# A graph kernel on one core: its opening is written anew (layout of x, first loads, seven constant products, a third chunk in quarter pieces)

## The chip, the cores and the metric

The kernel runs on one core of a Trainium2 chip. The metric is the device time of one execution in microseconds. Three executions of the kernel before gave 769.02, 769.07 and 769.9 us; the median is 769.07 us. One further execution was recorded by the hardware profiler, and all rows below come from it.

## The reference

Two graph layers over 4096 nodes with 256 features each, all in float32. `adj` is a 4096 x 4096 matrix, and nothing is left out for its zeros.

```python
def reference(x, adj, L0_gnn_W, L0_gnn_b, L1_gnn_W, L1_gnn_b):
    def _L0_gnn_ref(input, adj, W, b):
        h = jnp.einsum('ni,oi->no', input, W) + b
        return adj @ h
    def _L1_gnn_ref(x, adj, W, b):
        deg = adj.sum(axis=1)
        dis = (deg + EPS) ** (-0.5)
        a_norm = dis[:, None] * adj * dis[None, :]
        return (a_norm @ x) @ W.T + b
    x = _layernorm(x + _L0_gnn_ref(x, adj, L0_gnn_W, L0_gnn_b), axis=-1)
    x = _layernorm(x + _L1_gnn_ref(x, adj, L1_gnn_W, L1_gnn_b), axis=-1)
    return x
```

## The kernel before, in words

The output is made in 16 row steps: 8 groups of 512 output rows (`g` = 0 to 7) in layer 0, and the same 8 again (`g` = 8 to 15) in layer 1. The sum over the 4096 input nodes of one step is cut into 8 chunks (`k` = 0 to 7) of 512 nodes, and a chunk into 4 quarter pieces (`j`) of 128 nodes. A chunk of `adj` is 1 MB and goes to one of 4 slots of `raw`; a piece of it is 256 KB. What belongs to one chunk of `x` in `rows` is 512 KB.

Float32 products are made of three products of a shorter type: every operand is split into a rounded part (`hi`) and what is left (`lo`), and TensorE (PE) adds hi·hi, lo·hi and hi·lo into `gathered`. ScalarE (ACT) rounds: `adj_hi` and `feat_hi`. VectorE (DVE) subtracts: `adj_lo` and `feat_lo`. `adj_hi` and `adj_lo` have 2 slots each. A chunk is 24 products of 512 columns on PE (line 543 in all cases): first 8 of `feat_lo` with `adj_hi` (line 555), then 16 that alternate `feat_hi`·`adj_hi` and `feat_hi`·`adj_lo` (lines 560 and 561). The 16 wait for `adj_lo` of the whole chunk.

In step 0 the features must be loaded and split as well, so ACT and DVE do more per chunk than later: DVE makes `feat_lo` (`split_x`, line 475), `adj_lo` (`split_chunk`, line 337) and, for the row sums of `adj`, one addition of a raw chunk into `deg_acc` (`add_degrees`, line 346). There are 7 such additions for a step (numbered 1 to 7 here; number 1 adds chunks 0 and 1). A raw slot may be loaded anew when its chunk has been added: SyncE (SP), which issues all loads in program order, waits for the count `deg_added` ahead of the loads of chunk 4 and later ones.

The opening of step 0 (lines 189 to 199 on SP, 273 to 287 on ACT, 460 to 490 on DVE, 613 to 627 on PE) treats the first two chunks (`EARLY = 2`) in eight quarter pieces: SP issues for each piece a load of 128 KB of `x` and one of 256 KB of `adj`; ACT waits for both and rounds both; DVE subtracts both; PE makes 6 products. Chunks 2 to 7 are whole: load, round and subtract at once.

At the border of two steps PE makes chunk 0 of the next step first, then multiplies the gathered sum by the weights (`finish`, line 593; it waits for `gath_hi` from ACT and `gath_lo` from DVE), then reduces the folded row sums (`degrees`, line 581; it waits for `deg_part` from DVE).

Of the kernel before, what the change touches and what calls it, by code (L numbers as in the profile page):

```python
# [27 lines left out]
P = 128  # L28
# [13 lines left out]
EARLY = 2  # L42
assert EARLY == SPLIT and CH % RAW == 0 and CH % SPLIT == 0 and IB == JB

# [6 lines left out]
def graph_layers(nc, x, adj_t, w_t, biases, out):  # L51


    x_v = x.rearrange("(k j p) f -> k p j f", p=P, j=JB)
    out_v = out.rearrange("(r b p) f -> r p b f", p=P, b=IB)

    with ExitStack() as ctx:
# [41 lines left out]
        x_loaded = [sem(f"x_loaded{k}") for k in range(EARLY, CH)]  # L99
# [12 lines left out]

        piece_hi_ready = sem("piece_hi_ready")
# [42 lines left out]
        with nc.Block() as block:  # L156

            @block.sync
            def _(sp):
# [28 lines left out]

                for q in range(EARLY * JB):
                    k, j = divmod(q, JB)  # L190
                    sp.dma_start(rows[:, q, :], x_v[k, :, j, :]).then_inc(piece_loaded[q], 16)  # L191
                    sp.dma_start(half(raw, k, j, WIDE), adj_t[0, k, :, j, :]).then_inc(piece_loaded[q], 16)  # L192
                for k in range(EARLY, CH):
                    sp.dma_start(rows[:, k * JB:(k + 1) * JB, :], x_v[k]).then_inc(x_loaded[k - EARLY], 16)  # L194
                    if k >= RAW:
                        sp.wait_ge(deg_added, max(k - RAW, 1))
                    load_chunk(0, 0, k)
                    if k == 5:
                        sp.dma_start(w_raw, w_t.rearrange("l p h o -> p l (h o)")).then_inc(w_loaded, 16)
                        sp.dma_start(bias[:, :, :], biases.partition_broadcast(P)).then_inc(bias_loaded, 16)  # L200
# [19 lines left out]
            def _(act):  # L220
# [51 lines left out]

                for q in range(EARLY * JB):
                    k, j = divmod(q, JB)
                    act.wait_ge(piece_loaded[q], 32)
                    feat = nc.scalar.copy(feat_hi[:, q, :], rows[:, q, :])
                    adjacency = nc.scalar.copy(half(adj_hi, k, j, WIDE), half(raw, k, j, WIDE))  # L277
                    if j < JB - 1:
                        adjacency.then_inc(piece_hi_ready, 1)
                    else:  # L280
                        feat.then_inc(feat_hi_ready, 1)
                        adjacency.then_inc(hi_ready, 1)
                for k in range(EARLY, CH):
                    act.wait_ge(x_loaded[k - EARLY], 16)
# [51 lines left out]
            def _(dve):  # L336
# [83 lines left out]
                def row(g, layer, features=False):  # L420
# [3 lines left out]
                    for k in range(CH):  # L424
# [7 lines left out]
                        if k == 0:  # L432
                            if degrees:
                                add_degrees(g - 1, CH - 1)
                            split_gathered(g - 1)
# [19 lines left out]

                nc.vector.memset(ones[:, :], 1.0)
                nc.vector.memset(eps[:, 0:1], LN_EPS)
                nc.vector.memset(eps[:, 1:2], DEG_EPS).then_inc(constants_ready, 1)

                for q in range(EARLY * JB):  # L460
                    k, j = divmod(q, JB)
                    piece_ready(dve, piece_hi_ready, hi_ready, q)
                    feat = nc.vector.tensor_tensor(feat_lo[:, q, :], rows[:, q, :], feat_hi[:, q, :].bitcast(F32),
                                                   ALU.subtract)
                    adjacency = nc.vector.tensor_tensor(half(adj_lo, k, j, WIDE), half(raw, k, j, WIDE),
                                                        half(adj_hi, k, j, WIDE).bitcast(F32), ALU.subtract)
# [72 lines left out]
            def _(pe):  # L539
# [72 lines left out]

                for q in range(EARLY * JB):
# [68 lines left out]
```

## Time and profile before

| | |
|---|---|
| span of the profiled execution (first to last instruction) | 766.4 us |
| time, median of three | 769.07 us |
| what lies around the span, from these two | 2.7 us |
| PE busy | 752.9 us, 98% of the span |
| DVE busy | 551.3 us, 72% |
| ACT busy | 323.9 us, 42% |
| share of the chain that ended last held by PE | 96% |
| PE's first product starts at | 6.52 us |

The chain that ended last is the sequence of instructions, followed back from the end, of which each started as soon as the one before it allowed. A busy PE in these rows overlaps its own next instruction, so the distance between two starts is the cost of a product, not its shown duration. The time of the profiled execution itself was not recorded beside its span; the median of the three others is used for it.

### The profile page before, as it was taken

How to read it: one execution, taken by the hardware profiler on the slowest of the kernel's cores; microseconds unless marked ns; L12 is line 12 of the kernel's file. 1: busy time of each engine (PE TensorE's matmuls, PEld its weight loads, DVE VectorE, ACT ScalarE, POOL GpSimd, SP SyncE). 2: the span in 40 equal slices, each digit the busy share in tenths (PEclk: the TensorE clock that was granted, in tenths of full speed). 3: DMA queues.
4: the chain of work that ended last, by engine and by line, in shares of the span. 5: the costliest groups of instructions: out<-in, count | busy, mean ns of one | idle time of the engine just before them, and what ended most of it. 6: DMA issues, size and time to landing. Idle time of an engine off the chain costs nothing.

```text
span 766.4 us, 9398 instructions
## 1 busy us (share of the span) xinstructions
PE 752.9 (98%) x3520; PEld 631.1 (82%) x3520; DVE 551.3 (72%) x576; ACT 323.9 (42%) x292; POOL 0.2 (0%) x4
## 2 busy tenths in 40 slices
PE   6999999999999999999999999999999999999996
PEld 5788888888888888888888888888888888888885
DVE  6998988888898888988998563645546456464554
ACT  5643425325344253442567443343432434434352
POOL 0000000000000000000000000000000000000000
PEclk9999999999999999999999999999999999999999
DMA  8953635636355353644664556475464654546420
GB/s 308 388 175 157 220 110 220 218 112 219 115 223 209 133 205 125 230 182 155 212 236 171 206 172 200 166 236 181 161 236 164 208 203 167 192 179 228 165 82 28
DMA packets 28324, 143.68 MB, mean 187 GB/s; under 512 B 2576, under 2 KB 10768, under 8 KB 12176
## 3 DMA queue, kind: packets, MB, share of 16 engines
q1 hardware_dynamic: 28304, 143.40, 52.7%
q8 instruction: 14, 0.23, 0.1%
q14 instruction: 6, 0.05, 0.0%
HBM read 139.20 MB, written 4.19 MB: 187 GB/s over the span
## 4 chain that ended last, share of the span: by engine, by line
PE 96%; DMA 1%; SPq 1%; DVE 1%; ACT 1%; issue 0%; DVEq 0%
PE gathered L543 89%; PE lin L569 6%; DMA raw<-adj_t 1%; PE deg L589 1%; SPq L192 0%; SPq L191 0%; DVE adj_lo L342 0%; ACT adj_hi L229 0%; DVE summed L520 0%; ACT done L331 0%; DVE stats L525 0%; PE gathered L569 0%; DVE mean_var L531 0%; ACT root L325 0%; SPq L194 0%
## 5 line engine op out<-in xcount | busy, mean ns | idle before, releaser
L342 DVE TENSOR_TENSOR adj_lo<-raw,adj_hi 128x2048 fp32r<-128x2048 f32 x126 | 288.6, 2291 | 171.3 <-ACT adj_hi L229 170.2
L543 PE MATMUL gathered<-adj_hi,feat_hi 128*128 128x512 f32 x1024 | 398.3, 390 | 6.7 <-ACT adj_hi L277 6.5
L543 PE MATMUL gathered<-adj_lo,feat_hi 128*128 128x512 f32 x1024 | 397.5, 390 | 0.0
L229 ACT CAST adj_hi<-raw 128x2048 fp32r<-128x2048 f32 x126 | 241.0, 1913 | 315.6 <-PE gathered L543 289.4
L543 PE MATMUL gathered<-adj_hi,feat_lo 128*128 128x512 f32 x1024 | 256.8, 391 | 0.2 <-ACT adj_hi L229 0.2
L543 PEld LDWEIGHTS gathered<-adj_hi,feat_hi 128*128 128x128 f32 x1024 | 192.7, 188 | 47.2 <-ACT adj_hi L277 6.5
L543 PEld LDWEIGHTS gathered<-adj_lo,feat_hi 128*128 128x128 f32 x1024 | 192.5, 188 | 40.0
L543 PEld LDWEIGHTS gathered<-adj_hi,feat_lo 128*128 128x128 f32 x1024 | 191.6, 188 | 39.8 <-ACT adj_hi L229 0.6
L355 DVE TENSOR_TENSOR deg_acc<-deg_acc,raw 128x2048 f32<-128x2048 f32 x48 | 109.4, 2279 | 0.0
L236 ACT CAST gath_hi<-gathered 128x1024 fp32r (+1 forms) x15 | 15.2, 1017 | 58.6 <-PE gathered L543 58.6
L569 PE MATMUL lin<-w_hi,gath_hi 128*128 128x256 f32 x124 | 35.1, 283 | 0.1
L569 PE MATMUL lin<-w_hi,gath_lo 128*128 128x256 f32 x124 | 35.1, 283 | 0.0
L569 PE MATMUL lin<-w_lo,gath_hi 128*128 128x256 f32 x124 | 35.1, 283 | 0.0
L372 DVE TENSOR_TENSOR gath_lo<-gathered,gath_hi 128x1024 fp32r<-128x1024 f32 x15 | 18.4, 1224 | 22.5 <-ACT gath_hi L236 22.5
L569 PEld LDWEIGHTS lin<-w_hi,gath_hi 128*128 128x128 f32 x124 | 23.7, 191 | 0.9 <-issue 0.2
L569 PEld LDWEIGHTS lin<-w_lo,gath_hi 128*128 128x128 f32 x124 | 23.7, 191 | 0.6
L569 PEld LDWEIGHTS lin<-w_hi,gath_lo 128*128 128x128 f32 x124 | 23.7, 191 | 0.0
L399 DVE BATCH_NORM_STATS2 stats<-summed 128x6 f32<-128x256 f32 x60 | 22.4, 415 | 0.0
L351 DVE TENSOR_TENSOR deg_acc<-raw 128x2048 f32<-128x2048 f32 x8 | 18.2, 2276 | 0.0
L245 ACT ACTIVATE rows<-summed,shift,rstd 128x256 f32 (+1 forms) x32 | 16.6, 591 | 2.5 <-DVE shift L417 2.5
L245 ACT ACTIVATE done<-summed,shift,rstd 128x256 f32<-128x256 f32 x28 | 14.5, 592 | 0.0
L451 DVE SCALAR_TENSOR_TENSOR feat_lo<-rows,dis,feat_hi 128x256 fp32r<-128x256 f32 x32 | 13.3, 477 | 1.3 <-ACT feat_hi L302 1.3
(49 smaller groups left out, 166.3 us busy)
## 6 DMA issues: line engine op xcount, KB each, us to landing
raw<-adj_t SPq DMA_DIRECT2D x126, 1024.0 KB, 4.8
out<-done SPq DMA_DIRECT2D x7, 512.0 KB, 6.6
rows<-x SPq DMA_DIRECT2D x6, 512.0 KB, 9.3
raw<-adj_t SPq DMA_DIRECT2D x8, 256.0 KB, 4.8
rows<-x SPq DMA_DIRECT2D x8, 128.0 KB, 4.2
done<-w_t SPq DMA_DIRECT2D x1, 512.0 KB, 11.8
out<-done SPq DMA_DIRECT2D x4, 128.0 KB, 1.7
bias<-biases SPq DMA_DIRECT2D x1, 256.0 KB, 12.0
```

The source lines that it names most:

```text
L229: nc.scalar.copy(adj_hi[:, k % SPLIT, :], raw[:, k % RAW, :]).then_inc(hi_ready, 1)
L236: nc.scalar.copy(gath_hi[:, :], gathered[:, g % 2, :]).then_inc(gath_hi_ready, 1)
L245: last = nc.scalar.activation(into, summed[:, b, :], ACT.Identity, bias=shift[:, b:b + 1], scale=rstd[:, b:b + 1])
L342: nc.vector.tensor_tensor(adj_lo[:, k % SPLIT, :], raw[:, k % RAW, :], adj_hi[:, k % SPLIT, :].bitcast(F32), ALU.subtract).then_inc(lo_rea ...
L351: nc.vector.tensor_tensor(deg_acc[:, :], raw[:, 0, :], raw[:, 1, :], ALU.add).then_inc(deg_added, 1)
L355: nc.vector.tensor_tensor(deg_acc[:, :], deg_acc[:, :], raw[:, k % RAW, :], ALU.add).then_inc(deg_added, 1)
L372: nc.vector.tensor_tensor(gath_lo[:, :], gathered[:, g % 2, :], gath_hi[:, :].bitcast(F32), ALU.subtract).then_inc(gath_lo_ready, 1)
L399: nc.vector.bn_stats(stats[:, b, :], summed[:, b, :]).then_inc(row_stats, 1)
L451: last = nc.vector.scalar_tensor_tensor(feat_lo[:, j, :], rows[:, j, :], dis[:, j:j + 1], feat_hi[:, j, :].bitcast(F32), ALU.mult, ALU.sub ...
L543: return nc.tensor.matmul(half(gathered, parity, h, WIDE), half(feat, k * JB + j, h, P), half(adjacency, k % SPLIT, j, WIDE), start=start, ...
L569: last = nc.tensor.matmul(into, gath[:, columns], half(w, layer, h, F), start=(h == 0 and gath is gath_hi and w is w_hi), stop=(h == FH - ...
L589: last = nc.tensor.matmul(deg[:, b:b + 1], deg_part[:, b * P:(b + 1) * P], ones[:, :], start=True, stop=True)
```

## The change

- `x` is handed to the kernel with the 128 partitions outermost. A load of one chunk of `x` then has runs of 4 KB per partition where it had four runs of 1 KB.
- The loads of the first two quarter blocks of `x` (128 KB each) are issued by ACT, ahead of its table load. SP begins with the `adj` pieces 0 and 1, then one load of blocks 2 and 3 of `x`, pieces 2 and 3, and then for each chunk the whole `x` part ahead of its `adj` loads.
- `EARLY` is 3: chunk 2 also comes in four pieces, with its own waits for the slots of `adj_hi` and `adj_lo`.
- The first `feat_hi` block is rounded by DVE instead of ACT.
- DVE fills a part of `gath_lo` with ones, and PE makes seven 512-column products of it (into `lin`, which is overwritten later) ahead of its first real product.
- DVE's additions 5 and 6 of step 0 are made later: 5 after the last chunk, 6 and 7 in step 1, with `gath_lo` between them.

```diff
-EARLY = 2
+EARLY = 3
+WARM = 7
@@ SP
-                for q in range(EARLY * JB):
+                def load_piece(q):
                     k, j = divmod(q, JB)
-                    sp.dma_start(rows[:, q, :], x_v[k, :, j, :]).then_inc(piece_loaded[q], 16)
                     sp.dma_start(half(raw, k, j, WIDE), adj_t[0, k, :, j, :]).then_inc(piece_loaded[q], 16)
-                for k in range(EARLY, CH):
-                    sp.dma_start(rows[:, k * JB:(k + 1) * JB, :], x_v[k]).then_inc(x_loaded[k - EARLY], 16)
+                load_piece(0)
+                load_piece(1)
+                sp.dma_start(rows[:, 2:JB, :], x[:, 2:JB, :]).then_inc(x_loaded[0], 16)
+                load_piece(2)
+                load_piece(3)
+                for k in range(1, CH):
+                    blocks = slice(k * JB, (k + 1) * JB)
+                    sp.dma_start(rows[:, blocks, :], x[:, blocks, :]).then_inc(x_loaded[k], 16)
+                    if k < EARLY:
+                        for q in range(k * JB, (k + 1) * JB):
+                            load_piece(q)
+                        continue
                     if k >= RAW:
                         sp.wait_ge(deg_added, max(k - RAW, 1))
                     load_chunk(0, 0, k)
@@ ACT
+                for j in range(2):
+                    act.dma_start(rows[:, j, :], x[:, j, :]).then_inc(x_first_loaded[j], 16)
                 for q in range(EARLY * JB):
                     k, j = divmod(q, JB)
-                    act.wait_ge(piece_loaded[q], 32)
-                    feat = nc.scalar.copy(feat_hi[:, q, :], rows[:, q, :])
-                    adjacency = nc.scalar.copy(half(adj_hi, k, j, WIDE), half(raw, k, j, WIDE))
+                    if q > 0:
+                        if q < 2:
+                            act.wait_ge(x_first_loaded[q], 16)
+                        else:
+                            act.wait_ge(x_loaded[k], 16)
+                        feat = nc.scalar.copy(feat_hi[:, q, :], rows[:, q, :])
+                    act.wait_ge(piece_loaded[q], 16)
+                    if k >= SPLIT and j == 0:
+                        act.wait_ge(hi_used, k - SPLIT + 1)
+                        act.wait_ge(lo_ready, k - SPLIT + 1)
+                    adjacency = nc.scalar.copy(half(adj_hi, k % SPLIT, j, WIDE), half(raw, k, j, WIDE))
...
@@ DVE, opening and step 0
+                nc.vector.memset(gath_lo[:, 0:WIDE].bitcast(F32), 1.0).then_inc(warm_ready, 1)
...
+                dve.wait_ge(x_first_loaded[0], 16)
+                nc.vector.tensor_copy(feat_hi[:, 0, :], rows[:, 0, :]).then_inc(first_feat_ready, 1)
...
                 for k in range(EARLY, CH):
                     split_chunk(0, k)
-                    if k > EARLY:
+                    if k < CH - 2:
                         add_degrees(0, k - 1)
                     if k < CH - 1:
                         split_x(k + 1)
+                add_degrees(0, CH - 3)
                 split_w(0)
@@ DVE, row()
                         if k == 0:
+                            if same(g, 1):
+                                add_degrees(0, CH - 2)
+                                split_gathered(0)
                             if degrees:
                                 add_degrees(g - 1, CH - 1)
-                            split_gathered(g - 1)
+                            if not same(g, 1):
+                                split_gathered(g - 1)
@@ PE
+                pe.wait_ge(warm_ready, 1)
+                for _ in range(WARM):
+                    nc.tensor.matmul(lin[:, 0:2, :], gath_lo[:, 0:P], gath_lo[:, 0:WIDE], start=True, stop=True)
+                pe.wait_ge(first_feat_ready, 1)
@@ host
-        "x": np.ascontiguousarray(x), ...
+        "x": np.ascontiguousarray(np.asarray(x).reshape(N // P, P, F).transpose(1, 0, 2)), ...
```

SP's order of loads at the start, before (`rows<-x` are loads of x, `raw<-adj_t` loads of adj; 128x512 is a piece, 128x2048 a chunk):

```order
L191 DMA rows<-x 128x256
L192 DMA raw<-adj_t 128x512
L191 DMA rows<-x 128x256
L192 DMA raw<-adj_t 128x512
L194 DMA rows<-x 128x4x256
L161 DMA raw<-adj_t 128x2048
L194 DMA rows<-x 128x4x256
L161 DMA raw<-adj_t 128x2048
```

and the same place now:

```order
L194 DMA raw<-adj_t 128x512 x2
L198 DMA rows<-x 128x512
L194 DMA raw<-adj_t 128x512 x2
L203 DMA rows<-x 128x1024
L194 DMA raw<-adj_t 128x512 x4
L203 DMA rows<-x 128x1024
L194 DMA raw<-adj_t 128x512 x4
L203 DMA rows<-x 128x1024
L164 DMA raw<-adj_t 128x2048
```

The first list stands for its end only (six more pairs of the first kind lie in the middle); now the pieces come in fours behind the x of their chunk, and chunk 3 is the first that is loaded whole.

DVE behind the pieces, before (`deg_acc<-raw` is addition 1, `deg_acc<-deg_acc,raw` a later addition, 128x1024 `feat_lo` is `split_x`, 128x2048 `adj_lo` is a whole chunk; the first row is a part of piece 7, and the first whole chunk is chunk 2):

```order
L465 TENSOR_TENSOR adj_lo<-raw,adj_hi 128x512
L351 TENSOR_TENSOR deg_acc<-raw 128x2048
L479 TENSOR_TENSOR feat_lo<-rows,feat_hi 128x1024 [waits feat_hi_ready]
L342 TENSOR_TENSOR adj_lo<-raw,adj_hi 128x2048 [waits chunk_used,hi_ready]
L479 TENSOR_TENSOR feat_lo<-rows,feat_hi 128x1024 [waits feat_hi_ready]
L342 TENSOR_TENSOR adj_lo<-raw,adj_hi 128x2048 [waits chunk_used,hi_ready]
L355 TENSOR_TENSOR deg_acc<-deg_acc,raw 128x2048 [waits deg_added]
```

and now (the first row is a part of piece 11, and the first whole chunk is chunk 3):

```order
L501 TENSOR_TENSOR adj_lo<-raw,adj_hi 128x512
L374 TENSOR_TENSOR deg_acc<-raw 128x2048
L515 TENSOR_TENSOR feat_lo<-rows,feat_hi 128x1024 [waits feat_hi_ready]
L365 TENSOR_TENSOR adj_lo<-raw,adj_hi 128x2048 [waits chunk_used,hi_ready]
L378 TENSOR_TENSOR deg_acc<-deg_acc,raw 128x2048 [waits deg_added]
L515 TENSOR_TENSOR feat_lo<-rows,feat_hi 128x1024 [waits feat_hi_ready]
L365 TENSOR_TENSOR adj_lo<-raw,adj_hi 128x2048 [waits chunk_used,hi_ready]
```

Addition 1 stands behind four more pieces, and addition 2 right behind the first whole chunk.

DVE from chunk 7 of step 0 into step 1, before (`w_lo` is the split of the weights, `gath_lo` the split of the gathered sum, the last two rows fold the row sums):

```order
L342 TENSOR_TENSOR adj_lo<-raw,adj_hi 128x2048 [waits chunk_used,hi_ready]
L355 TENSOR_TENSOR deg_acc<-deg_acc,raw 128x2048 [waits deg_added]
L472 TENSOR_TENSOR w_lo<-done,w_hi 128x512 [waits w_hi_ready]
L342 TENSOR_TENSOR adj_lo<-raw,adj_hi 128x2048 [waits chunk_used,hi_ready,bias_loaded]
L355 TENSOR_TENSOR deg_acc<-deg_acc,raw 128x2048 [waits deg_added]
L372 TENSOR_TENSOR gath_lo<-gathered,gath_hi 128x1024 [waits gath_hi_ready]
L361 TENSOR_TENSOR deg_acc<-deg_acc 128x1024 [waits deg_added]
L366 TENSOR_TENSOR deg_part<-deg_acc 128x512 [waits deg_folded]
```

and now:

```order
L365 TENSOR_TENSOR adj_lo<-raw,adj_hi 128x2048 [waits chunk_used,hi_ready]
L378 TENSOR_TENSOR deg_acc<-deg_acc,raw 128x2048 [waits deg_added]
L508 TENSOR_TENSOR w_lo<-done,w_hi 128x512 [waits w_hi_ready]
L365 TENSOR_TENSOR adj_lo<-raw,adj_hi 128x2048 [waits chunk_used,hi_ready,bias_loaded]
L378 TENSOR_TENSOR deg_acc<-deg_acc,raw 128x2048 [waits deg_added]
L395 TENSOR_TENSOR gath_lo<-gathered,gath_hi 128x1024 [waits gath_hi_ready]
L378 TENSOR_TENSOR deg_acc<-deg_acc,raw 128x2048 [waits deg_added]
L384 TENSOR_TENSOR deg_acc<-deg_acc 128x1024 [waits deg_added]
L389 TENSOR_TENSOR deg_part<-deg_acc 128x512 [waits deg_folded]
```

The additions of these rows are 6 and 7 before, and 5, 6 and 7 now; one of them has come in between `gath_lo` and the folds.

## Rows read from the trace of the kernel before

**Rows 1.** The page, busy us, share of the span and instructions

```profile
PE 752.9 (98%) x3520; PEld 631.1 (82%) x3520; DVE 551.3 (72%) x576; ACT 323.9 (42%) x292; POOL 0.2 (0%) x4
```

**Rows 2.** The chain that ended last, start us, length us, what

```profile
8.78 8.82 DMA raw<-adj_t
...
17.63 1.92 ACT adj_hi L229
...
19.57 2.30 DVE adj_lo L342
...
21.92 36.60 PE gathered L543 x160
...
62.18 43.67 PE gathered L543 x192
```

**Rows 3.** Timeline of the opening, start us, us, engine, line, operation

```profile
0.74 0.39 SPq L191 DMA_DIRECT2D rows<-x  x1
...
1.20 0.42 SPq L192 DMA_DIRECT2D raw<-adj_t  x1
...
5.54 0.40 ACT L276 CAST feat_hi<-rows 128x256 fp32r<-128x256 f32 x1 [3.53 <-DMA raw<-adj_t]
5.85 0.61 ACT L277 CAST adj_hi<-raw 128x512 fp32r<-128x512 f32 x1
...
6.52 1.22 PE L543 MATMUL gathered<-adj_hi,feat_hi 128*128 128x512 f32 x2 [6.52 <-ACT adj_hi L277]
...
10.10 0.69 PE L543 MATMUL gathered<-adj_hi,feat_lo 128*128 128x512 f32 x2
```

**Rows 4.** Windows, last three columns: granted PE clock, DMA share, GB/s

```profile
3.00:4.00 1.00, 0.00 (x0) 0.00 (x0) 0.00 (x0) 0.00 (x0) 0.00 (x0) 1.00 0.90 102
...
20.00:21.00 1.00, 1.00 (x6) 0.82 (x5) 1.00 (x1) 0.48 (x1) 0.00 (x0) 1.00 0.99 353
...
30.50:31.50 1.00, 1.00 (x6) 0.84 (x5) 1.00 (x2) 0.32 (x1) 0.00 (x0) 1.00 1.14 379
```

**Rows 5.** Timeline from piece 7 to the start of chunk 4

```profile
14.47 0.43 DVE L463 TENSOR_TENSOR feat_lo<-rows,feat_hi 128x256 fp32r<-128x256 f32 x1
...
15.42 2.29 DVE L351 TENSOR_TENSOR deg_acc<-raw 128x2048 f32<-128x2048 f32 x1
...
17.73 0.33 SPq L161 DMA_DIRECT2D raw<-adj_t  x1
...
21.60 1.91 ACT L229 CAST adj_hi<-raw 128x2048 fp32r<-128x2048 f32 x1 [1.11 <-DMA raw<-adj_t]
...
23.54 2.29 DVE L342 TENSOR_TENSOR adj_lo<-raw,adj_hi 128x2048 fp32r<-128x2048 f32 x1 [0.54 <-ACT adj_hi L229]
...
25.72 1.98 PE L543 MATMUL gathered<-adj_hi,feat_lo 128*128 128x512 f32 x8
25.74 1.92 ACT L229 CAST adj_hi<-raw 128x2048 fp32r<-128x2048 f32 x1 [1.28 <-DMA raw<-adj_t]
...
29.08 2.28 DVE L342 TENSOR_TENSOR adj_lo<-raw,adj_hi 128x2048 fp32r<-128x2048 f32 x1
...
31.16 1.98 PE L543 MATMUL gathered<-adj_hi,feat_lo 128*128 128x512 f32 x8
```

**Rows 6.** The page, DMA issues: count, size each, median us to landing

```profile
raw<-adj_t SPq DMA_DIRECT2D x126, 1024.0 KB, 4.8
```

**Rows 7.** Timeline at the border of steps 0 and 1

```profile
47.58 1.92 ACT L229 CAST adj_hi<-raw 128x2048 fp32r<-128x2048 f32 x1 [3.61 <-PE gathered L543]
...
53.12 1.02 ACT L236 CAST gath_hi<-gathered 128x1024 fp32r<-128x1024 f32 x1 [3.61 <-PE gathered L543]
...
57.49 0.69 DVE L366 TENSOR_TENSOR deg_part<-deg_acc 128x512 f32<-128x512 f32 x1
...
61.23 0.95 PE L589 MATMUL deg<-ones,deg_part 128*128 128x1 f32 x8
62.05 2.09 PE L543 MATMUL gathered<-adj_hi,feat_lo 128*128 128x512 f32 x8
```

More of the change, by code:

```diff
@@ L41 @@
 DEG_EPS = 1e-8
-EARLY = 2
-assert EARLY == SPLIT and CH % RAW == 0 and CH % SPLIT == 0 and IB == JB
+EARLY = 3
+WARM = 7
+assert SPLIT <= EARLY < RAW and CH % RAW == 0 and CH % SPLIT == 0 and IB == JB
 def same(g, n):
@@ L51, in graph_layers @@
 def graph_layers(nc, x, adj_t, w_t, biases, out):
-    x_v = x.rearrange("(k j p) f -> k p j f", p=P, j=JB)
     out_v = out.rearrange("(r b p) f -> r p b f", p=P, b=IB)
@@ L98, in graph_layers @@
         raw_loaded = [sem(f"raw_loaded{s}") for s in range(RAW)]
-        x_loaded = [sem(f"x_loaded{k}") for k in range(EARLY, CH)]
+        x_loaded = [sem(f"x_loaded{k}") for k in range(CH)]
+        x_first_loaded = [sem(f"x_first_loaded{j}") for j in range(2)]
         piece_loaded = [sem(f"piece_loaded{q}") for q in range(EARLY * JB)]
@@ L110, in graph_layers @@
         feat_lo_ready = sem("feat_lo_ready")
+        warm_ready = sem("warm_ready")
+        first_feat_ready = sem("first_feat_ready")
         piece_hi_ready = sem("piece_hi_ready")
@@ L283, in _ @@
                 for k in range(EARLY, CH):
-                    act.wait_ge(x_loaded[k - EARLY], 16)
+                    act.wait_ge(x_loaded[k], 16)
                     blocks = slice(k * JB, (k + 1) * JB)
@@ L458, in _ @@
                 nc.vector.memset(eps[:, 1:2], DEG_EPS).then_inc(constants_ready, 1)
+                dve.wait_ge(x_first_loaded[0], 16)
+                nc.vector.tensor_copy(feat_hi[:, 0, :], rows[:, 0, :]).then_inc(first_feat_ready, 1)
+                dve.wait_ge(first_feat_ready, 1)
                 for q in range(EARLY * JB):
                     k, j = divmod(q, JB)
-                    piece_ready(dve, piece_hi_ready, hi_ready, q)
+                    if q > 0:
+                        piece_ready(dve, piece_hi_ready, hi_ready, q)
                     feat = nc.vector.tensor_tensor(feat_lo[:, q, :], rows[:, q, :], feat_hi[:, q, :].bitcast(F32),
                                                    ALU.subtract)
-                    adjacency = nc.vector.tensor_tensor(half(adj_lo, k, j, WIDE), half(raw, k, j, WIDE),
-                                                        half(adj_hi, k, j, WIDE).bitcast(F32), ALU.subtract)
+                    if q == 0:
+                        piece_ready(dve, piece_hi_ready, hi_ready, q)
+                    if k >= SPLIT and j == 0:
+                        dve.wait_ge(chunk_used, k - SPLIT + 1)
+                    adjacency = nc.vector.tensor_tensor(half(adj_lo, k % SPLIT, j, WIDE), half(raw, k, j, WIDE),
+                                                        half(adj_hi, k % SPLIT, j, WIDE).bitcast(F32), ALU.subtract)
                     feat.then_inc(piece_feat_lo_ready if j < JB - 1 else feat_lo_ready, 1)
@@ L671 @@
     arrays = {
-        "x": np.ascontiguousarray(x), "adj_t": adj_t, "w_t": w_t,
+        "x": np.ascontiguousarray(np.asarray(x).reshape(N // P, P, F).transpose(1, 0, 2)), "adj_t": adj_t, "w_t": w_t,
         "biases": np.stack([np.asarray(L0_gnn_b), np.asarray(L1_gnn_b)]),
```

## The prediction

> **What bounds the kernel now.** I read the busy shares first: PE is busy 98% of the span and DVE, the next, 72% [rows 1]. Then the chain that ended last: from 21.92 us on it is PE without a gap, 160 products in 36.60 us and then 192 in 43.67 us, which is 0.2275 us a product [rows 2]. So the change can win or lose only in how much PE has done when it begins to run without a break, and whether other engines then keep ahead of it; every us there is a us at the end, because the 96% of the chain that is PE stays as it is. In the chain, what stands ahead of 21.92 is the landing of chunk 2 at 17.60 (8.78 + 8.82), ACT's rounding of it to 19.55, and DVE's subtraction to 21.87 [rows 2]. The opening's timeline gives the rest: the first product starts at 6.52, and its first eight products take 3.58 us, to 10.10, where 8 x 0.2275 is 1.82 [rows 3]; the window that shows the granted clock reads 1.00 there as everywhere, but 0.45 us for 512 columns is the pace of 1.2 GHz, and 0.2275 that of 2.4. Before it PE had done nothing.
>
> **What PE could gain.** Step 0 and the first chunk of step 1 are 216 products; from 6.52 they would end at 55.65 at full pace, and end at 58.52 (21.92 + 36.60). So 2.87 us are lost behind the start: 1.76 to the clock and 1.1 to the waits for chunk 2. Beside that the start itself can move.
>
> **Part 1, start and clock.** SP issues the first `adj` piece at 0.74 instead of 1.20. ACT's round began 4.34 after that issue, at 5.54, with the `x` block first; now the `adj` piece goes first (its own 0.65 to PE was 5.85 to 6.52) [rows 3]. So PE's first real product comes at 0.74 + 4.34 + 0.67 = 5.75. The bounds: 3.5 if the first transfer now lands in about 2 us, 6.5 if the second queue gives nothing. The seven constant products need DVE's fill of 512 columns, which no row shows: between nothing and the 0.69 of its 512-column fold [rows 7]; I take 0.5, near that row. They start about 1.4, at the slow pace of 0.45 end about 4.5, and write a bank that is not read before step 1, so they delay nothing. ACT's two load issues (0.4 to 0.5 each by SP's) come out of the 3.53 us that it waited for the first landing [rows 3]. Whether PE is at full pace at 5.75 is open after a gap of a us: it wants chunk 3 at 5.75 + 72 x 0.2275 = 22.1 if so, and at 23.9 if it must first spend the 3.58 us of before.
> The Trainium skill (TensorE: Matmul & The Clock Gate, section What's actually happening) says that the throttled state is the default and that activity releases it, which the 3.58 us agree with; by that rule the seven products give PE back up to those 1.76 us, and without it nothing; the sum moves by 0.1 us between the two, because part 2 ends later than either.
>
> **Part 2, the landing of chunk 3.** Chunk 3 is now the first whole chunk, as chunk 2 was. The bytes ahead of its landing are the same as before, 6 MB, in nearly the same order, and the engines that move them are already full [rows 4]. Chunk 3 was there at 21.60 less 0.03 [rows 5]. What changes is the length of the runs. A chunk's `x` and `adj` (1573 KB) came 3.97 us apart (17.63 and 21.60) [rows 2, 5]. In 1 KB runs a window moves 353 GB/s, in the 2 KB runs of the weights 379 [rows 4]; 524 KB of `x` at 353 take 1.49 us, which leaves 2.48 us for `adj`, 422 GB/s in 8 KB runs. Runs of 4 KB are in no row: between 379 and 422, I take 400, so 1.31 us. Three chunks of `x` (1 to 3) save 0.18 each, 0.54; blocks 2 and 3 in 2 KB runs 0.05; chunk 2 in 2 KB pieces costs 2.77 - 2.48 = 0.29. Sum: 0.3 earlier, landing 21.27. The bounds: 0.65 earlier again with 422 for `x`, the 0.46 of the earlier issue and 1.3 us if the slow first transfers (102 GB/s from 3 to 4 us [rows 4]) are gone: 19.2; later if the pieces run at 353 too and the 0.46 is lost to the second queue: 22.3.
> From the landing on the path is that of before: ACT starts at 21.30, DVE 1.94 later (21.60 to 23.54) at 23.24, PE has `adj_lo` 2.35 after that (19.57 to 21.92) at 25.59, and the 16 products take 3.80 (21.92 to 25.72) [rows 2, 5]. PE's own wish, 22.1 + 8 x 0.2275 = 23.9, is earlier (25.7 with the slow clock, about the same). Chunk 4 starts at 25.59 + 3.80 = 29.4, against 31.16 [rows 5]: **1.76 us earlier**. PE's early start and clock thus end in a wait of about 1.0 us for chunk 3's `adj_hi` and 0.5 for its `adj_lo`.
> The Trainium skill (DMA: Bandwidth & Descriptors, section Issuing engines are not separate DMA queues) says that loads from several issuing engines share the same 16 engines and save only issue time. The DMA share of 0.99 agrees [rows 4]; by that rule the second queue is worth nothing behind the first us, by its opposite the landing goes towards 19.2.
>
> **Part 3, does the rest keep ahead?** DVE's period for a chunk, `feat_lo` + `adj_lo` + an addition, is 5.54 (23.54 to 29.08), PE's 24 x 0.2275 = 5.46 [rows 5, 2]. Chunk 4's `adj_lo` ends 5.54 + 2.35 after 23.24, at 31.13; PE wants it at 29.4 + 1.82 = 31.2. Chunks 5 and 6 lose 0.08 each: a stall of 0.1 in all, which I leave in the range. From chunk 6 on there is no addition between, so DVE gains 2.2.
> Addition 1 now stands behind 12 pieces. Piece 11 lands 3.8 ahead of chunk 3, at 17.5; 0.65 on ACT and 0.95 on DVE (14.47 to 15.42) make 19.1, the addition (15.42 and its 2.29) ends 21.4, and SP issues chunk 4 then, not at 17.73 [rows 5, 3]. At the median landing of 4.8 us [rows 6] it lies there at 26.2 and is rounded at 28.1, ahead of 29.4. This wait holds SP's queue: the loads of chunk 5 follow and land 3.97 later, at 30.2, rounded at 32.1 against PE's 34.9; the weights and the rest have more.
> At the border everything of PE comes 1.76 earlier. DVE: chunk 6 done at 42.2, chunk 7 at 45.5, addition 5 47.7, weights 48.3, chunk 0 50.5 (its `adj_hi` from 47.58 - 1.76), addition 6 52.7, `gath_lo` 53.9 (ACT's `gath_hi` 53.12 + 1.02 - 1.76 = 52.4), addition 7 56.1, folds 58.0; PE wants `gath_lo` at 56.6 and `deg_part` at 61.23 - 1.76 = 59.5 [rows 7]. The old end of `deg_part` was 58.2. Nothing is late, with 1.5 us to spare.
>
> **The sum.** Span 766.4 - 1.8 = 764.6; with the 2.7 around it, 767.3, that is the median 769.07 less 1.76.
>
> **The rivals.**
> *Transfers come sooner.* The second queue and the longer runs shorten the slow start, and chunk 3 lands between 19.2 and 20.5. For it: the engines moved 102 GB/s at 3 to 4 us with a share of 0.90, so something other than bytes held them [rows 4]. Against it: the same first touch remains. `adj_lo` of chunk 3 is then there at 23.5 to 24.8 and chunk 4 starts 27.3 to 28.6: 2.5 to 3.9 us faster, 765.2 to 766.6.
> *The gain is hidden.* Quarter pieces of chunk 2 move slower than its whole load, the early start is eaten by the wait for chunk 3, and the landing is at 21.9 or later: 0 to 1.1 us, 768.0 to 769.1. For it: PE's early start changes nothing that a landing of 21.9 decides.
> *Slower: chunk 4 comes late.* Its issue goes from 17.73 to 21.4. Before, its landing took 8.0 us (ACT at 25.74 [rows 5]), with the queue full. PE loses from the point where it lands later than 31.16 - 1.94 = 29.2, 7.8 us after the issue. If loads wait 11 us, ACT rounds at 32.4, chunk 4 starts at 34.4 and the kernel is 3.2 us slower, 772.3. Against it: chunk 3 has landed by then and only `x` of chunk 4 lies ahead.
> *The clock isn't raised by constant products.* Then PE wants chunk 3 at 23.9, as above: 0.1 us more, inside the forecast.
>
> **How the numbers follow.** Forecast, landing 20.5 to 21.9, gain 1.1 to 2.5: 0.50. Sooner: 0.28. Hidden: 0.18. Slower: 0.04. A measurement here tells 0.2%, 1.54 us, from no change. Two thirds of the forecast's range lie beyond that: faster 0.33 + 0.28 = 0.61; same 0.17 + 0.18 = 0.35; slower 0.04. The range, 765.8 to 768.5, leaves out the far end of the sooner case (gains over 3.3) and gains under 0.6, some 0.2 together.
>
> **What would show it.** In the changed profile: seven products before 5 us, the first real one near 5.75; the first piece's products 0.23 or 0.45 apart; PE idle about 1.0 us at chunk 3 for `adj_hi` and then 0.5 for `adj_lo`; chunk 3 rounded from 21.3; chunk 4's products from 29.4; no PE wait from there to the border; SP's issue of chunk 4 near 21.4. The prediction is wrong if chunk 3 lands outside 20.5 to 21.9, if PE waits for a later chunk, or if the 192 products of a later step take another time than 43.67 us.

## The result, and the profile after

| | us, median (lowest to highest) | ratio to before, 95% |
|---|---|---|
| before | 769.07 (768.58 to 769.90) | |
| after | 766.46 (766.02 to 767.18) | 0.997 (0.9959 to 0.998) |

Each kernel ran five times; the three times of before that are given above are among its five. The kernel is faster by 0.3%, 2.6 us by the medians, and by the interval between 1.5 and 3.2. The profiled execution of the changed kernel is the longest of the five, 767.18 with a span of 765.4, so 1.78 us lie around the span; the five spans have a median of 764.7.

The page of the changed kernel, span, busy us, share and count, answers to [rows 1]:

```profile
span 765.4 us, 9423 instructions
PE 756.3 (99%) x3527; PEld 633.7 (83%) x3527; DVE 552.4 (72%) x584; ACT 324.1 (42%) x297; POOL 0.2 (0%) x4
```

PE is busy 3.4 us longer than before, and 3.35 of it are the constant products. The share says nothing of the gain; what does is the chain that ended last (start us, us, what), which answers to [rows 2]:

```profile
0.74 4.27 DMA raw<-adj_t
...
5.04 0.63 ACT adj_hi L300
...
5.80 36.87 PE gathered L580 x152
...
42.71 14.81 PE gathered L580 x64
57.52 2.87 PE lin L606 x24
```

Before, the landing of chunk 2, ACT and DVE stood in the chain to 21.92. Now it is PE from the first piece on, with one break at 42.7. Step 0's closing products start at 57.52 instead of 58.52 (21.92 + 36.60), and the span is shorter by the same 1.0 us. That this record gives 1.0 and the medians 2.6 has two causes: the record of before is one of its shorter executions (its span is 766.4; the spans measured since have a median of 767.0), and that of after is its longest.

The opening's timeline (start us, us, engine, line, operation, idle before), PE only, answers to [rows 3]:

```profile
1.46 3.35 PE L652 MATMUL lin<-gath_lo 128*128 128x512 f32 x7 [1.46 <-DVE gath_lo L483]
5.80 1.19 PE L580 MATMUL gathered<-adj_hi,feat_hi 128*128 128x512 f32 x2 [0.99 <-ACT adj_hi L300]
...
9.35 1.05 PE L580 MATMUL gathered<-adj_hi,feat_lo 128*128 128x512 f32 x2
10.21 0.73 PE L580 MATMUL gathered<-adj_lo,feat_hi 128*128 128x512 f32 x2
```

The seven constant products end at 4.8, PE is idle for 0.99 us, and the real products then run 0.43 us apart, the pace of 1.2 GHz, until about 10.35. The chunks (timeline again, ACT, DVE, SP's queue and PE) answer to [rows 5]:

```profile
20.95 1.92 ACT L242 CAST adj_hi<-raw 128x2048 fp32r<-128x2048 f32 x1 [1.45 <-DMA raw<-adj_t]
...
21.87 0.33 SPq L164 DMA_DIRECT2D raw<-adj_t  x1
...
22.90 2.29 DVE L365 TENSOR_TENSOR adj_lo<-raw,adj_hi 128x2048 fp32r<-128x2048 f32 x1
...
24.38 1.98 PE L580 MATMUL gathered<-adj_hi,feat_lo 128*128 128x512 f32 x8
...
26.70 1.91 ACT L242 CAST adj_hi<-raw 128x2048 fp32r<-128x2048 f32 x1 [2.89 <-DMA raw<-adj_t]
...
27.42 0.33 SPq L164 DMA_DIRECT2D raw<-adj_t  x1
...
38.41 1.92 ACT L242 CAST adj_hi<-raw 128x2048 fp32r<-128x2048 f32 x1 [1.45 <-DMA raw<-adj_t]
...
40.36 2.29 DVE L365 TENSOR_TENSOR adj_lo<-raw,adj_hi 128x2048 fp32r<-128x2048 f32 x1 [0.55 <-ACT adj_hi L242]
...
42.71 0.19 PEld L580 LDWEIGHTS gathered<-adj_hi,feat_hi 128*128 128x128 f32 x1 [0.46 <-DVE adj_lo L365]
```

Read from the top: chunk 3 is rounded from 20.95, and PE, slow at first, comes to it at 24.38, without a wait. SP issues chunk 4 at 21.87, behind addition 1. Chunk 6, issued by SP at 27.42, is rounded from 38.41 only, 11 us later. The weight load for the last 16 of its 24 products waits for DVE, and the chunk takes 5.78 us to the start of the next (40.70 to 46.48) where the others take 5.44: 0.34 lost. The windows (busy us of PE, PEld, DVE, ACT, POOL; granted PE clock, DMA share, GB/s) show the opening and the time of SP's wait:

```profile
5.50:11.00 5.50, 5.20 (x13) 4.15 (x14) 4.04 (x9) 3.83 (x10) 0.00 (x0) 1.00 1.04 389
21.00:22.00 1.00, 1.00 (x6) 0.84 (x5) 1.00 (x2) 1.00 (x1) 0.00 (x0) 1.00 0.06 25
22.00:23.00 1.00, 1.00 (x6) 0.83 (x5) 1.00 (x2) 1.00 (x2) 0.00 (x0) 1.00 0.74 90
23.00:24.00 1.00, 1.00 (x6) 0.82 (x5) 1.00 (x1) 0.81 (x1) 0.00 (x0) 1.00 0.46 106
```

The transfers run at 389 GB/s in the opening, and then the 16 DMA engines stand almost idle from 21 to 22 us: everything is landed, and SP is held. The clock column reads 1.00 through the slow stretch too, so the pace has to be read from the starts.

### The profile page after: what moved, and what is told of

It reads as the page before. It is cut to its first block, busy times and chain, and to the rows that moved or that the text cites. A ratio compares the mean times of both kernels' runs of the same rounds, so it can differ in the third digit from the quotient of the medians.

```text
span 765.4 us, 9423 instructions
## 1 busy us (share of the span) xinstructions
PE 756.3 (99%) x3527; PEld 633.7 (83%) x3527; DVE 552.4 (72%) x584; ACT 324.1 (42%) x297; POOL 0.2 (0%) x4
## 4 chain that ended last, share of the span: by engine, by line
PE 98%; DMA 1%; DVE 0%; ACT 0%; issue 0%; DVEq 0%
PE gathered L580 92%; PE lin L606 6%; PE deg L626 1%; DMA raw<-adj_t 1%; DVE summed L557 0%; ACT done L354 0%; DVE stats L562 0%; PE gathered L606 0%; ACT adj_hi L300 0%; DVE mean_var L568 0%; ACT root L348 0%; DVE rstd L565 0%; DVEq L556 0%; DVE shift L571 0%
```

## The experiments

The expectations name the theories by letters and say in words what each holds. The theory after the result: the longer runs of `x` are what brings the bytes sooner, and two limits in a row then hold PE, the slow products at the start and the load that SP issues late. Rivals: the gain is the constant products' or the second queue's; or it is in the additions that were moved. Medians below; each ratio is to before, run in the same set on the same chip. The medians of before in these sets are 769.07, 768.75, 768.71 and 768.83, so a difference of less than 0.4 us between kernels of different sets says little.

**No constant products.**
```diff
-WARM = 7
+WARM = 0
```


> The changed kernel without the seven constant products (0 instead of 7). In the profile of the changed kernel PE ran at the slow pace until 10.35 us although the seven products had run from 1.46 to 4.5. Theory A (the seven products are too few to raise the clock; the gain comes from the earlier start and the loads): the time stays within 0.4 us of 766.5, and PE's first real products are slow for 3.4 to 4.6 us from 5.8 on. Theory B (in most executions the seven products do raise the clock early, and the profiled one was unlucky): the time rises by 0.7 to 1.8 us, to 767.2 to 768.3.

766.70, 0.9975 (0.9965 to 0.9985): 0.24 more than after, which its interval does not tell from nothing. That is theory A's time, but the slow stretch is 6.4 us long and not 3.4 to 4.6. PE of this kernel at the end of its slow stretch:

```profile
10.98 1.04 PE L580 MATMUL gathered<-adj_hi,feat_hi 128*128 128x512 f32 x2
11.84 0.66 PE L580 MATMUL gathered<-adj_hi,feat_lo 128*128 128x512 f32 x2
```

14 products are slow, to about 12.1 instead of 10.35, and no wait is left anywhere up to the border. The seven products thus went with a stretch that ends 1.8 us sooner, but gave back little of it: chunk 4 starts 0.68 later here (30.50 and 29.82), and at the border 0.34 are left (57.86 and 57.52), as the record of after loses 0.34 at chunk 6. Nor is that difference surely theirs: before, without any, had slow products to about 10.3.

**Constant products up to the first piece.**
```diff
-WARM = 7
+WARM = 11
```


> The changed kernel with 11 constant products instead of 7, so that PE has no gap between them and its first real product at 5.8 us. Both theories expect real products at full pace from about 6 us. Theory A1 (PE's slow stretch sets the end): chunk 4 starts 0.8 us earlier than its 29.82, no new wait, the time falls by 0.8 to 2.0 us, to 764.5 to 765.7. Theory A2 (the late load of chunk 4, issued at 21.87 behind addition 1, delays the loads of chunks 4 to 6 and PE waits for chunk 6 whatever its clock): PE waits 1.0 us or more ahead of chunk 6's second part, and the time falls by less than 0.4 us.

766.53, 0.997 (0.996 to 0.9981), as after. The gap before the real products is gone and they run at full pace from 7.1, three us sooner, yet the median stays. (Between the two records, the shortest of this kernel and the longest of after, chunk 4 starts 1.36 us earlier and the span is 0.9 shorter.) The chain of this kernel says where a part goes:

```profile
24.04 2.30 DVE deg_acc L378
...
26.36 11.12 DMA raw<-adj_t
...
37.50 1.93 ACT adj_hi L242
...
39.45 2.30 DVE adj_lo L365
...
41.80 14.82 PE gathered L580 x64
```

PE comes to chunk 6 earlier and finds it late: addition 2 (DVE, 24.04) frees its buffer, the load takes 11.1 us, and rounding and subtraction follow. Chunks 5 and 6 take 11.68 us together (33.90 to 45.58) instead of 10.88, so 0.8 are lost there: theory A2's time, with a shorter wait than its 1.0.

**Addition 1 behind piece 7, so that SP is not held.**
```diff
                     if q == 2 * JB - 1:
+                        add_degrees(0, 1)
...
-                add_degrees(0, 1)
```


> The changed kernel with DVE's addition 1 right behind piece 7 instead of behind piece 11, so that SP may issue chunk 4's load at about 17.1 us instead of 21.87, and the DMA engines no longer stand idle from 21 to 23 us. Theory A2 (late load of chunk 4): chunk 6 is rounded 1.5 to 2.5 us earlier, PE's wait of 0.34 us there goes, the time falls by 0.3 to 0.8 us. Theory A1 (PE's slow stretch): the same wait goes, but PE is as slow as before up to 10 us: the time falls by 0.3 at the most. Both: DVE's pieces 8 to 11 come 2 us later, still ahead of PE.

766.42, 0.9969 (0.9957 to 0.9981), again as after. SP issues chunk 4 at 17.03 instead of 21.87, chunk 6 is rounded from 34.87, and PE waits for nothing; but it is slow until 9.75. SP and ACT in its timeline:

```profile
17.03 0.33 SPq L164 DMA_DIRECT2D raw<-adj_t  x1
...
34.87 1.92 ACT L242 CAST adj_hi<-raw 128x2048 fp32r<-128x2048 f32 x1 [1.98 <-PE gathered L581]
```

**Both.**
```diff
-WARM = 7
+WARM = 11
...
                     if q == 2 * JB - 1:
+                        add_degrees(0, 1)
...
-                add_degrees(0, 1)
```


> Both edits: 11 constant products, and addition 1 behind piece 7. If the slow stretch and the late load are two limits that lie one behind the other, neither edit alone gives much and both together give 1.0 to 2.0 us: 764.5 to 765.5, with chunk 4 from 29.0 us (bound by the landing of chunk 3 at 20.9 plus its rounding and subtraction) and no wait at chunk 6. If only the clock matters, this is the same as 11 products alone within 0.3 us; if only the load matters, the same as the early addition alone.

765.63 (765.48 to 766.03), 0.996 (0.9947 to 0.9974), 0.83 less than after, a little short of the 1.0 to 2.0 that were expected of both. Its chain:

```profile
1.46 4.82 PE lin L653 x11
6.28 49.71 PE gathered L581 x216
```

216 products in 49.71 us are 0.230 each, where 0.2275 would be full pace. The rest is DVE: chunks 4 to 6 take 5.60, 5.52 and 5.54 us, as DVE needs 5.54 for one and PE 5.44. Each limit hid the other: one alone removed gave 0.0 or 0.1, both together 0.8. These four kernels ran in one set, where the medians are 766.70, 766.53, 766.42 and 765.63.

**A better fit: the kernel with both, with ten constant products, and addition 4 behind chunk 6.**
```diff
-WARM = 11
+WARM = 10
...
-                    if k < CH - 2:
+                    if k in (3, 4):
                         add_degrees(0, k - 1)
+                    elif k == 6:
+                        add_degrees(0, 4)
```


> The version that the first four runs point to: addition 1 behind piece 7, 10 constant products instead of 11 (11 ended 0.4 us after the first piece was ready), and addition 4 behind chunk 6 instead of chunk 5 (with 11 products DVE's 5.54 us a chunk held PE's chunks 4 to 6 back by 0.3 us). If both remaining losses go: first real product at 5.75, no wait up to the border, span 763.1 to 763.5, time 764.9 to 765.3. If DVE's lag isn't what held chunks 4 to 6, or the tenth product ends before the clock rises: as 11 products with the early addition, 765.6.

765.67 (765.18 to 765.81), 0.9957 (0.9943 to 0.997). That misses the 764.9 to 765.3 that I expected. The record has PE from 5.79 on, 0.49 us sooner than with eleven products, and a span of 763.4 against 763.9, but it is the shortest of its five, and the medians of the two do not differ. DVE's lag has not gone either: chunks 4 and 5 still take 5.53 and 5.55 us. These two are the fastest versions here.

**Before, with twelve constant products.** Of the change this kernel has the constant products alone.
```diff
+                nc.vector.memset(gath_lo[:, 0:WIDE].bitcast(F32), 1.0).then_inc(warm_ready, 1)
...
+                for _ in range(12):
+                    nc.tensor.matmul(lin[:, 0:2, :], gath_lo[:, 0:P], gath_lo[:, 0:WIDE], start=True, stop=True)
```


> The kernel before, with nothing changed but 12 constant products on TensorE ahead of its first real one (from about 1.46 to 6.5 us). Real products then run at full pace from about 6.6 us. Theory A2 (loads and their rounding set when PE gets through the opening): PE reaches chunk 2 at 17.4 instead of 19.3 and waits there 2 us longer, for adj_lo of chunk 2 at 21.9 as before; the profiled span stays at 766.2 to 766.6 and the median falls by 0.3 to 0.9 us, only because executions with a long slow stretch no longer pass that point. Theory A1 (PE's slow stretch sets the end): the time falls by 1.4 to 2.2 us.

769.68 against 768.71, 1.0011 (1.0002 to 1.002): slower, where both theories had the time fall. PE runs the pieces at full pace, comes to chunk 2 sooner, and waits; its timeline, then windows with the granted clock in the third column from the end:

```profile
20.10 2.57 PE L545 MATMUL gathered<-adj_hi,feat_lo 128*128 128x512 f32 x8 [2.13 <-ACT adj_hi L230]
22.47 0.75 PE L545 MATMUL gathered<-adj_hi,feat_hi 128*128 128x512 f32 x1
23.01 0.63 PE L545 MATMUL gathered<-adj_lo,feat_hi 128*128 128x512 f32 x1
23.44 0.63 PE L545 MATMUL gathered<-adj_hi,feat_hi 128*128 128x512 f32 x1
```

```profile
20.10:22.40 2.30, 2.30 (x8) 1.56 (x8) 2.30 (x2) 1.11 (x2) 0.00 (x0) 0.81 1.06 382
22.40:25.40 3.00, 3.00 (x9) 2.41 (x9) 2.39 (x2) 2.63 (x2) 0.00 (x0) 0.57 1.02 395
```

Behind the wait of 2.13 us the products run 0.43 apart until 25, and the granted clock falls to 0.57. The wait takes back what the faster start had gained: chunk 2 starts at 20.10, and in the second record of before (the last run below) at 20.15. The clock then costs 1.15 us, as chunk 2 takes 7.25 us to the start of the next and there 6.10. The eleven executions of this kernel fit that: the mean granted clock is 0.998 in the shortest (768.66) and 0.994 in the longest (771.70). The Trainium skill (TensorE: Matmul & The Clock Gate, section HAM oscillation — how this bites in real kernels) says that waits for data between bursts of products bring the clock down again; this record agrees, with its wait of 2.13 us.

**Two chunks in pieces.**
```diff
-EARLY = 3
+EARLY = 2
...
-                    if k < CH - 2:
+                    if EARLY < k < CH - 2:
```


> The changed kernel with two chunks in quarter pieces instead of three (chunk 2 whole again; additions 1 and 2 follow as in the kernel before). Chunk 2 lands near 17.0, its adj_lo is there at 21.3, and PE, which comes to it at 18.9 with its slow stretch, waits about 0.9 us; on the other side addition 1 comes 4 us earlier and chunk 4 is issued at about 17, so no wait is left at chunk 6. If the third chunk in pieces is worth its wait: chunk 4 starts at 30.6, the time rises by 0.3 to 1.0 us to 766.8 to 767.5. If the two effects cancel: within 0.3 us of 766.5.

766.92, 0.9974 (0.9964 to 0.9985): 0.46 more than after. The time lies in the first range, but the wait of 0.9 us that was to give it is not there: the record shows no wait, 0.06 us lost at one chunk, and a span of 765.1, so it does not say where the 0.46 would come from.

**Two chunks in pieces, with ten constant products.**
```diff
-EARLY = 3
-WARM = 7
+EARLY = 2
+WARM = 10
...
+                    if EARLY < k < CH - 2:
```


> The changed kernel with two chunks in quarter pieces and 10 constant products: the two-chunk variant, with PE at full pace from its first real product. PE then comes to chunk 2 near 16.8, its adj_hi is there at 18.3 and its adj_lo at 20.6, so it waits 1.5 and 0.5 us. Theory A3 (a wait of that length makes the TensorE clock fall, as in the kernel before with 12 products): products behind the wait start 0.43 us apart for some us, the granted clock is under 0.9 in that window, and the time is 766.9 or more although the opening ran at full pace. Rival A2 (the wait alone counts): no slow products behind it, chunk 4 from 29.8, time 766.4 to 766.9.

766.64, 0.9972 (0.9961 to 0.9984). PE at chunk 2:

```profile
18.15 2.06 PE L580 MATMUL gathered<-adj_hi,feat_lo 128*128 128x512 f32 x8 [0.52 <-DVE feat_lo L515]
20.26 0.50 PE L580 MATMUL gathered<-adj_hi,feat_hi 128*128 128x512 f32 x1
```

It waits 0.52 and then 0.3 us instead of 1.5 and 0.5, and the products behind stay at full pace, so half a microsecond did not bring the clock down where 2.13 did; a wait of 1.5 was not tested. At full pace the third chunk in pieces is worth 766.64 less 765.67 (ten products and addition 1 early in both, addition 4 one chunk later in the second), about 1.0 us.

**The additions 5, 6 and 7 in their old places.**
```diff
-                            if same(g, 1):
-                                add_degrees(0, CH - 2)
-                                split_gathered(0)
...
-                            if not same(g, 1):
-                                split_gathered(g - 1)
+                            split_gathered(g - 1)
...
-                    if k < CH - 2:
+                    if k > EARLY - 1:
...
-                add_degrees(0, CH - 3)
```


> The changed kernel with additions 5, 6 and 7 of step 0 in the places of the kernel before (5 behind chunk 6, 6 behind chunk 7, 7 in step 1 ahead of gath_lo). By the rows of the changed kernel DVE then ends chunk 7's adj_lo at 48.2 where PE wants it at 48.3, and gath_lo at 56.6 where PE wants it at 57.4. Theory: the moved additions are worth nothing where PE waits for chunk 6's load anyway; the time stays within 0.3 us of 766.5. Rival: DVE is late from chunk 7 on, 0.5 us slower or more, with a PE wait at chunk 7 or at the border.

766.77, 0.9973 (0.9963 to 0.9984): 0.3 more, inside the spread. The record shows no wait.

That also says something of the wait at chunk 6 in the record of after. Up to chunk 6 the loads of this kernel are the same, and so they are without constant products; PE starts slowly in both, chunk 6 is rounded from 37.56 and 36.90, and PE does not wait. In the record of after the transfers fall to 234 GB/s from 13 to 14 us, where the six other kernels with this layout, these queues and three chunks in pieces move 385 to 389, and chunk 3 is rounded from 20.95, in the six from 19.86 to 20.26. So the 0.34 lost there is likely a mark of that longest execution.

**`x` in its old layout**, the new queues and order kept.
```diff
+    x_v = x.rearrange("(j p) f -> p j f", p=P)
...
-                    sp.dma_start(rows[:, blocks, :], x[:, blocks, :]).then_inc(x_loaded[k], 16)
+                    sp.dma_start(rows[:, blocks, :], x_v[:, blocks, :]).then_inc(x_loaded[k], 16)
...
```


> The changed kernel with x in its old layout: the loads in the same order and from the same two queues, but in runs of 1 KB per partition. If the length of the runs matters as the prediction had it (0.18 us for each of three chunks of x, 0.05 for blocks 2 and 3), chunk 3 is rounded 0.6 us later than in the changed kernel, but PE with its slow stretch comes there 1.5 us after it is ready; chunk 6 comes 0.6 to 1.0 us later and the wait of PE there grows: the time goes up by 0.3 to 0.8 us, to 766.7 to 767.3. Rival: the layout is worth nothing, within 0.2 us.

768.43 (768.01 to 768.87), 0.9991 (0.9982 to 1.0): 2.0 us of the gain are gone, where 0.3 to 0.8 or nothing was expected. PE is at full pace from its first product and waits for pieces; chunk 3 is rounded from 21.95, a us later than in the record of after and 1.7 to 2.1 later than in the six other kernels of the new layout. The last break of PE in the chain is at chunk 6:

```profile
28.41 11.13 DMA raw<-adj_t
...
39.57 1.92 ACT adj_hi L243
...
41.51 2.31 DVE adj_lo L366
...
43.86 14.82 PE gathered L581 x64
```

From 5 to 20 us the transfers move 366 GB/s here, 389 in the record of after and 398 to 401 in those six, at a share of 1.02 to 1.04 in all of them. Against the six that is 0.5 MB less in 15 us, or 1.2 us at 400 GB/s: the engines are as busy and move less. The layout changes the addresses of the runs as well as their length, and no run separates the two.

**The first two `x` blocks issued by SP**, in turn with pieces 0 and 1.
```diff
-                load_piece(0)
-                load_piece(1)
+                for j in range(2):
+                    sp.dma_start(rows[:, j, :], x[:, j, :]).then_inc(x_first_loaded[j], 16)
+                    load_piece(j)
...
-                for j in range(2):
-                    act.dma_start(rows[:, j, :], x[:, j, :]).then_inc(x_first_loaded[j], 16)
```


> The changed kernel with the first two blocks of x issued by SP too, in turn with the adj pieces 0 and 1, instead of by ACT. The first adj piece is then issued at 1.20 instead of 0.74 and the rest 0.9 us later. If issue time is all that the second queue saves, the first real product of PE comes at 6.2 to 6.3 instead of 5.7 to 5.8, chunk 3 is rounded at the same time (the transfers are full), and the time goes up by 0.3 to 0.6 us. Rival (the two queues move the first data faster): the first product comes at 6.5 or later, chunk 3 comes 1 us later, the time goes up by 1 us or more.

767.38 (766.46 to 768.75), 0.998 (0.9971 to 0.9989): 0.92 more than after, where 0.3 to 0.6 was expected. The two issues and the gaps behind them take 0.93 us of SP's queue (0.74 to 1.20 and 1.66 to 2.13), and with the transfers full every later load stands that much later. Only its longest execution has a record. There the first product comes at 6.13, near the first theory's 6.2 to 6.3, but chunk 3 is rounded from 22.41, 1.46 later than in after's longest, which is nearer to the rival. So that the issue time is the cause is likely and not shown. The Trainium skill (DMA: Bandwidth & Descriptors, section Issuing engines are not separate DMA queues) says that several issuing engines save the issue time alone, and that this is usually small beside the transfer itself. The 0.46 for an issue is small beside the 4.8 us to the landing of such a block; the first half no run here settles. The 0.92 are about a third of the gain.

**Before once more, unchanged**, to see how its executions differ.

> The kernel before, unchanged, for a second recorded execution: its first one had a span of 766.4 us, its timed executions have spans of 766.3 to 768.0 with a median near 767.0. Theory: in an ordinary execution the first stretch at the slow pace is longer than the 3.6 us of the first record, or the clock falls once more at the wait for chunk 2; chunk 3 starts at 26.1 to 26.9 instead of 25.7. If this record again shows 766.4 and 3.6 us, it leaves that open.

768.75, with a span of 767.0. Its chain, beside [rows 2]:

```profile
9.04 9.13 DMA raw<-adj_t
...
18.19 1.92 ACT adj_hi L229
...
20.13 2.30 DVE adj_lo L342
...
22.48 36.58 PE gathered L543 x160
```

Chunk 2 lands at 18.17 instead of 17.60, everything behind it is 0.56 later, and the span 0.6 longer. Its first product even comes 0.50 sooner, at 6.02. PE's slow stretch is longer, to about 10.9 from 6.02, but it is not what costs the time, as PE then waits for chunk 2:

```profile
20.15 2.11 PE L543 MATMUL gathered<-adj_hi,feat_lo 128*128 128x512 f32 x8 [0.72 <-ACT adj_hi L229]
```

So what parts these two executions is that landing, and not the start or the clock, as I had expected; chunk 3 starts at 26.25, inside the range that I gave, for another reason.

## Why the prediction came out as it did, point by point

The time, 766.46 against 767.3, lies in the range. The steps fared differently.

- **Start of the real products, 5.75:** it was 5.80. The constant products start at 1.46 and end by 4.8, where 1.4 and 4.5 were said; DVE's fill took 0.48 for the 0.5 estimated.
- **The clock, "0.1 us between the two":** without the seven products the time is 0.24 longer, which the spread does not tell from 0.1. The reason did not hold. It was to be that PE meets chunk 3 too early in either case; PE in fact came to it late, at 24.38, with `adj_hi` there since 22.87, and `adj_lo` was there at 25.19, ahead of the 16 products that wait for it (26.19). The slow stretch was 4.55 us long, with the constant products, where 3.58 was the longest that the working allowed.
- **Landing of chunk 3, 21.27:** it was 20.92, inside the bounds, but 19.8 to 20.2 in the six other kernels with this layout, these queues and three chunks in pieces, and so outside the 20.5 to 21.9 that the working names as its test. The term that was mis-sized is the length of the runs: 0.54 for three chunks of `x`, 0.3 in sum with the pieces. In the old layout the time is 2.0 us longer and chunk 3 is rounded 1.0 us later than in the record of after, 1.7 to 2.1 later than in the six. The working took a rate for each size of run from windows, on the view that the engines are full and only the rate counts. The share of 1.04 in the old layout bears that view out, and 366 against 398 to 401 GB/s makes up some 1.2 us of it. SP's issues of single loads were also longer there, up to 1.24 us; how much of the rest they make up is not shown.
- **Two readings in the same working:** the window of 379 GB/s does not show the weights' 2 KB runs. Of its 318 packets 290 are of 512 B to 2 KB; the 2 KB ones passed mostly from 28 to 30 us, at 373 and 388 GB/s, so the number stood by luck. And from 21.27 the terms named for the bounds give 18.9 and 21.9, not 19.2 and 22.3. Neither decided the outcome.
- **PE waits of 1.0 and 0.5 us at chunk 3:** neither was there, because of the two steps above. Chunk 4 started at 29.82, predicted 29.4: two misses, an earlier landing and a slower PE, that met within 0.4 us by luck.
- **SP's issue of chunk 4 at 21.4, landed at 26.2 and rounded by 28.1:** 21.87, 26.68 and 28.61, so the waiting load was priced about right.
- **"The weights and the rest have more":** this missed, and with it the forecast that PE waits for no later chunk, one of the signs that the prediction named for being wrong. In the record chunk 6 was issued at 27.42 and rounded from 38.41, and it is what PE waits for. It is the "slower" rival's mechanism, an 11 us load behind a late issue, at chunk 6 and not 4, and for 0.34 us instead of 3.2. Behind a slow start only the record of after shows it; behind a start at full pace (eleven products) it costs 0.8.
- **Border:** no wait of PE, `deg_part` from 58.23 and wanted at 60.4.
- **The sum:** the span was to be 764.6, and the median of the five is 764.7. The miss of 0.84 us in the time is "the 2.7 around it", where 1.78 lie around the spans measured. The 2.7 set the span of one execution against the median of others, and that execution was a short one. So the agreement in the span is luck as well: from the usual 767.0 of before the gain is 2.3, and 1.76 was forecast.

The measured 766.46 lies just beyond the forecast's own band (gains of 1.1 to 2.5, 766.6 to 768.0) and in that of "transfers come sooner", 765.2 to 766.6. The landing points the same way: 20.92 in the record after is still the forecast's, but the six kernels just named round chunk 3 from 19.9 to 20.3. More did not come of it because PE was slow to 10.35 and chunk 6 late, and these two removed together give 0.8 back (0.5 if each gain is taken over the before of its own set, 3.1 and 2.6).

Undone one by one, the parts cost 2.0 (layout of `x`), 0.9 (second queue), 0.5 (third chunk), 0.3 (additions) and 0.2 (constant products). That is 3.9, more than the whole change gives, so they overlap and do not add up. Over the before of their own sets these kernels keep gains of 0.4, 1.5, 1.8, 1.9 and 2.1 of the 2.6; the order is the same, and the last two are near what the sets differ by. The new order of the loads and the first `feat_hi` on DVE were not undone by themselves.

Three things stay open: whether ten constant products that end on time are better than eleven that end 0.4 late, which five executions of each do not tell; what ends the slow stretch (6.4 us of real products without constant ones, 4.55 in the record after, 4.0 with addition 1 early, though nothing ahead of it differs, and none at all in the old layout and with one queue, where PE stood idle for 1.0 to 1.3 us as well); and where exactly the one-queue kernel loses its 0.9 in a typical execution. The Trainium skill (TensorE: Matmul & The Clock Gate, section What's actually happening) says that the number of slow products at a start varies between runs of one kernel, by which this would be chance; the two records of before, slow to about 10.3 from 6.52 and to about 10.9 from 6.02, agree.

## What to carry to other kernels

In an opening that the transfers bound, try first a layout that gives the first loads long runs per partition (2.0 us here), then taking issues off a queue that is full (0.9 us here, by a cause that is likely and not shown). Look behind the limit you remove for the next one in the same chain: two limits in a row show nothing when either goes alone, and an engine that starts faster into an unmoved landing can come out slower (1.0 us here). A load that stands behind a wait in its queue holds every load behind it, so follow all of them, and compare a change of a few tenths of a per cent by several executions, not by one record against one median.

## What the runs showed of the hardware

- PE's clock fell after a single wait of 2.13 us at full pace (granted 0.81 and 0.57 behind it), and did not after waits of 0.5 and 0.3 us.
- The granted clock read 1.00 while products ran 0.43 us apart in an opening; it showed the later fall only.
- A 1 MB load whose median from issue to landing is 4.8 us took 10.3 to 11.1 us in the six kernels in which addition 1 had held SP, and 7.6 to 8.0 us in five in which it had not (chunk 6 each time). Most of that is what was still on the way: 4.0 MB passed in the 11.0 us after its issue in the changed kernel, at 365 GB/s, and 3.0 MB in the 7.6 us of the kernel with both edits, at 393.
- With `x` in its old layout, in runs of 1 KB, the transfers moved 366 GB/s from 5 to 20 us, in the new layout 398 to 401 in six records, at the same share of 1.03 to 1.04.
- The issue of one load took between 0.33 us and 2.01 us of SP's queue while the transfers were full (0.33 for chunk 4 at 17.73 and 2.01 for the `x` of chunk 6 at 20.30, both before).
